# Masked key copies of two attention layers: from GpSimd to ScalarE

## What was changed

GpSimd's function for the masked copies goes. ScalarE writes them instead with one activation for each r and all four batches (`Copy`, with column r of `rmask` as the scale): self copies 0 and 1 at the end of step 6, 2 and 3 in step 7 ahead of the copy of the values, cross copies 0 to 3 at the ends of steps 11 to 14. TensorE waits for all four copies where it waited for those of its batch.

```diff
@@ GpSimd
-            def mask_keys(w, nk, done, ready, g, name, many):
-                for b in range(GROUP):
-                    gp.wait_ge(ready, at(g, name, b + 1 if many else 1))
-                    nc.gpsimd.tensor_tensor(
-                        km[w][:, b, :, 0:nk],
-                        kev[w][:, b, 0:nk].rearrange("p (o t) -> p o t", o=1).broadcast_to([P, 4, nk]),
-                        rmask[:].rearrange("p (r o) -> p r o", o=1).broadcast_to([P, 4, nk]),
-                        ALU.mult).then_inc(done, 1)
...
-                    if c is not None and k == 6:
-                        mask_keys(0, TOK, k_s, ke_s, c, "ke_s", True)
...
-                    if x is not None and k == 12:
-                        mask_keys(1, KEYS, kc_s, kce_s, x, "kce_s", False)
@@ ScalarE
+            def mask_keys(w, nk, r, done):
+                nc.scalar.activation(km[w][:, :, r, 0:nk], kev[w][:, :, 0:nk], ACT.Copy,
+                                     scale=rmask[:, r:r + 1]).then_inc(done, 1)
...
@@ first_task
                 if c is not None and k == 7:
+                    mask_keys(0, TOK, 2, k_s)
+                    mask_keys(0, TOK, 3, k_s)
                     act.wait_ge(v_p, at(c, "v_p", 1))
                     v_copy(0, psA, TOK, v_s)
@@ second_task
+                if c is not None and k == 6:
+                    act.wait_ge(ke_s, at(c, "ke_s", GROUP))
+                    mask_keys(0, TOK, 0, k_s)
+                    mask_keys(0, TOK, 1, k_s)
+                if x is not None and 11 <= k < 15:
+                    if k == 11:
+                        act.wait_ge(kce_s, at(x, "kce_s", 1))
+                    mask_keys(1, KEYS, k - 11, kc_s)
@@ TensorE, scores
-                        pe.wait_ge(k_s, at(g, "k_s", b + 1))
+                        pe.wait_ge(k_s, at(g, "k_s", 4))
...
-                        pe.wait_ge(kc_s, at(g, "kc_s", b + 1))
+                        pe.wait_ge(kc_s, at(g, "kc_s", 4))
```

## What the kernel has to compute

```python
x = x + L0_xattn(ctx, ctx, layernorm(x), ...)          # one head of 128, 120 keys
x = x + L0_ffn(layernorm(x), ...)                      # self attention, 16 heads, 128 keys;
                                                       # q, k, v weights mixed from 4 experts per batch
x = x + L1_xattn(layernorm(x), ctx, mask, ...)         # cross attention, 16 heads, 120 keys
x = x + L1_ffn(layernorm(x), ...)                      # 8 experts, the top 2 per token

# in the second and third block
q, k, v = split_heads(...)
scores = einsum('bhqd,bhkd->bhqk', q, k) / sqrt(8)     # per head
out = einsum('bhqk,bhkd->bhqd', softmax(scores), v)
```

## Where the time went without the edit

| engine | busy us | share of the span | instructions |
|---|---|---|---|
| TensorE (PE) | 1514.7 | 85% | 11835 |
| VectorE (DVE) | 1191.3 | 67% | 3397 |
| ScalarE (ACT) | 1114.0 | 63% | 2975 |
| GpSimd (POOL) | 749.0 | 42% | 1249 |
| of it the masked copies (line 654) | 126.3 | 7% | 128 (mean 1019 ns) |

### One profiled run, no edit

The page is one execution under the profiler, slowest core; times in us unless marked ns, Lnnn a source line. Parts: engine busy times, 40 slices in busy tenths (PEclk is TensorE's granted clock), DMA queues, the critical chain, the costliest instruction groups (busy, mean ns, idle before and its releaser), DMA issues.

```text
span 1780.7 us, 38503 instructions
## 1 busy us (share of the span) xinstructions
PE 1514.7 (85%) x11835; PEld 1029.6 (58%) x11835; DVE 1191.3 (67%) x3397; ACT 1114.0 (63%) x2975; POOL 749.0 (42%) x1249
## 2 busy tenths in 40 slices
PE   3487999989889899899998989899989883399998
PEld 2354565655555555556555655565656542299997
DVE  1464779788787888887777788878787753033333
ACT  1254677867777777767776767676768751155554
POOL 2213334445454444444444344545445334045555
PEclk9996899989999998989898999998989975699999
DMA  2000000000000000000000000000000001677774
GB/s 78 9 10 15 6 13 7 22 9 24 6 24 12 18 12 23 7 24 6 24 6 24 6 24 6 24 12 13 6 13 25 2 13 59 229 243 241 228 231 134
DMA packets 65767, 83.87 MB, mean 47 GB/s; under 512 B 18250, under 2 KB 35334, under 8 KB 65632
## 3 DMA queue, kind: packets, MB, share of 16 engines
q1 hardware_dynamic: 58720, 69.69, 12.3%
q0 software_dynamic: 6912, 12.75, 2.0%
HBM read 61.95 MB, written 24.10 MB: 48 GB/s over the span
## 4 chain that ended last, share of the span: by engine, by line
issue 37%; PE 27%; POOL 23%; DVE 5%; SPq 3%; ACT 2%; POOLq 1%; DMA 1%; DVEq 0%; ACTq 0%
PE psS L1241 13%; PE psA L1241 7%; POOL km L654 4%; POOL rstd L570 3%; PE psT L1483 3%; POOL XB L579 3%; POOL sorted_rows L629 2%; POOL minus L566 2%; POOL ve L567 1%; POOL prod L606 1%; PE psO L1241 1%; POOL seen L601 1%; PE psX L1241 1%; DVE nm L1089 1%; POOL rstd L559 1%
## 5 line engine op out<-in xcount | busy, mean ns | idle before, releaser
L1089 DVE TENSOR_REDUCE nm<-psS 128x4 f32<-128x512 f32 (+1 forms) x512 | 341.6, 667 | 138.8 <-PE psS L1241 107.9
L771 ACT ACTIVATE pt<-psT 128x1024 f32<-128x1024 f32 (+1 forms) x256 | 263.0, 1027 | 260.6 <-PE psT L1483 260.6
L1241 PE MATMUL psS<-km,qg 32*128 32x512 f32 (+1 forms) x1024 | 308.6, 680 | 2.7 <-DVE sd L1094 2.4
L1483 PE MATMUL psT<-ident,pr 128*128 128x128 f32 (+1 forms) x2048 | 293.7, 291 | 0.0
L784 ACT ACTIVATE pr<-psS,nm 128x128 f32<-128x128 f32 (+1 forms) x1024 | 290.9, 384 | 0.0
L1483 PEld LDWEIGHTS psT<-ident,pr 128*128 128x128 f32 (+1 forms) x2048 | 255.7, 150 | 11.9 <-issue 10.4
L566 POOL TENSOR_TENSOR minus<-zerot,mv 128x1 f32<-128x1 f32 x128 | 37.0, 289 | 421.1 <-DVE mv L954 421.1
L780 ACT ACTIVATE pr<-sd 128x512 f32<-128x512 f32 (+1 forms) x256 | 160.1, 626 | 60.2 <-DVE sd L1094 60.2
L714 POOL DMA_INDIRECT out_x<-res,where x120 | 116.5, 971 | 160.8 <-DVE res L1233 113.1
L1094 DVE TENSOR_TENSOR sd<-psS,nm 128x512 f32<-128x512 f32 (+1 forms) x256 | 172.6, 674 | 9.9
L654 POOL TENSOR_TENSOR km<-kev,rmask 128x512 f32<-128x512 f32 (+1 forms) x128 | 126.3, 1019 | 125.2 <-ACT kev L823 122.2
(11 more groups left out here) (227 smaller groups left out, 2808.0 us busy)
## 6 DMA issues: line engine op xcount, KB each, us to landing
we<-in_experts SPq DMA_DIRECT2D x120, 257.0 KB, 3.2
rw<-sorted_rows SPq DMA_DIRECT2D x60, 260.0 KB, 2.7
sorted_rows<-empty SPq DMA_DIRECT2D x29, 260.0 KB, 2.3
X<-in_x SPq DMA_DIRECT2D x16, 256.0 KB, 2.7
ctx_in<-in_ctx SPq DMA_DIRECT2D x16, 240.0 KB, 2.9
msk_in<-in_mask SPq DMA_DIRECT2D x16, 240.0 KB, 2.5
out_x<-res,where POOLq DMA_INDIRECT x120
sorted_rows<-RW,dest POOLq DMA_INDIRECT x64, 2.5
```

The source lines that it names most:

```text
L771: nc.scalar.activation(pt[n % 2][0:nk], psT[0:nk].rearrange("p a (h t) -> p (a h) t", t=P), ACT.Copy).then_inc(pt_s, 1)
L1089: nc.vector.tensor_reduce(m, src, AX_X, ALU.max, negate=True).then_inc(nm_s, 1)
L1241: return nc.tensor.matmul(out, lhsT, rhs, start=start, stop=stop, **kw)
L1483: last = nc.tensor.transpose(psT[0:nk, h // 4, (h % 4) * P:(h % 4 + 1) * P], pr[n % 2][:, h, 0:nk], ident[:])
```

## Expected

The prediction took TensorE, busy for 79.8 us of 88 us, as setting the pace. Its terms, 1.25 + 1.1 - 0.4, near 1.9 us a cycle, made 30 us over 16 cycles, 22 kept: 1811 us, range 1783 to 1845 us.

## Timing with the edit

The edit cost 2.2% of the run time.

The changed kernel takes 1835.59 us (median of four runs, 1834.08 to 1837.33), the kernel before 1794.65 us in the runs beside it: a ratio of 1.0221, with a 95% interval from 1.0142 to 1.03. It is slower; whether by 2% or more, the interval leaves open. The profiled execution took 1837.33 us, with a span of 1835.5 us. The kernel before spreads more from one execution to the next than the one after (1782.5 to 1811.37 us over all runs of this study), and its profiled execution, at 1782.5 us, was its quickest; so the two traces differ by 54.8 us where the medians differ by 40.9 us.

A forecast was written before the change was run, and what follows sets the result against it.

The forecast's parts named there:

- The work leaves an engine that doesn't set the pace and goes to one that TensorE waits for.: Whole cycle: 126.3 us leave GpSimd, which has long idle stretches; eight ScalarE operations add 5 us of work a cycle.
- Of the self copies, the first two are free, and the other two delay the copy of the values, and with it TensorE, by 1.25 us a cycle.: Step 6: two copies fit into 2.70 us of ScalarE's idle time; the other two show in full, 2 x 0.63 us.
- The cross copies cost about 1.1 us a cycle.: Steps 11 to 14, with little idle time on ScalarE: 0.3 + 0 + 0.4 + 0.4 us of delay a cycle.
- VectorE, without GpSimd's masks, gives back 0.4 us.: A VectorE operation slowed beside GpSimd's masks, which TensorE waited for, gets quicker: about 0.4 us a cycle comes back.
- The operation I named: A VectorE operation that took 0.71 us and not 0.29 us beside GpSimd's masks; the prediction said TensorE waited for it.
- Of the sum of 30 us I keep 22, as later waits will swallow some; a gap can also lower the clock.: Over 16 cycles: near 1.9 us each, 30 us, of which 22 kept; a lower TensorE clock was named as making it worse.
- 0.63 us from the exponentials of the same sizes: Time taken for each wide ScalarE operation from SBUF to SBUF; eight of them add 5 us of work a cycle.

## Looking back

### Why the prediction was right, and which of its steps failed

The direction and the range were right: 1811 us was forecast, from 1783 to 1845 us, and 1835.59 us was measured. The point lies 24.6 us too low; 5.9 us of that is the kernel before, which took 1794.65 us beside the changed one and 1788.76 us in the runs that the forecast started from. A loss of about 22 us was forecast, and 40.9 us was measured. Three of the steps that led to the forecast failed.

The main cause of the loss is two of the self copies: they stand on ScalarE ahead of the copy of the values, so that TensorE waits 1.21 us longer in each cycle, and behind that wait it runs at a lower granted clock for one or two steps.

- *The work leaves an engine that doesn't set the pace and goes to one that TensorE waits for.* Right. GpSimd's busy time fell by 125.2 us, to 623.8 us, and the kernel became slower all the same.
- *Of the self copies, the first two are free, and the other two delay the copy of the values, and with it TensorE, by 1.25 us a cycle.* Right: step 7 grew from 4.91 to 6.12 us, by 1.21 us. Two operations on ScalarE, 1.32 us together, ahead of a copy that TensorE waits for, lengthen a gap in TensorE from 0.20 to 1.41 us. With the two moved to the idle time one step ahead, and all eight still on ScalarE, the kernel took 1788.82 us (ratio to the kernel before 0.9946); with only such a delay added to the kernel before, 1843.03 us (1.0278).
- *The cross copies cost about 1.1 us a cycle.* The sizes were near (steps 12 to 14 grew by 0.76 us), but the cost did not stay. In step 15 VectorE waits for a bias that GpSimd computes behind its scatter, before and after the change, and TensorE waits for VectorE. That wait of TensorE fell from 12.3 us (13 times) to 0.3 us (twice), and the 0.76 us went into it: step 15 fell from 7.58 to 6.55 us, and with the cross copies back on GpSimd it took 7.58 us again. Some of it is given back at a lower clock in step 1 (from 5.20 to 6.45 us). With the self copies alone on ScalarE the kernel took 1842.56 us, no less than with both on ScalarE.
- *VectorE, without GpSimd's masks, gives back 0.4 us.* The operation I named did fall from 0.71 to 0.29 us, and VectorE is busy for 7.7 us less in all. But the 0.76 us that I took for a wait of TensorE are idle time of its weight load alone, and they stayed at 0.76 us. In the kernel before, four score matmuls ran from 856.64 us on for 1.13 us, and the matmul behind that load started at 857.69 us without idle time. There was nothing to give back.
- *Of the sum of 30 us I keep 22, as later waits will swallow some; a gap can also lower the clock.* This is the step that missed the size. I named the clock and left it out of the sum, and took something off instead. In steps 8 and 9, behind the gap, the mean granted clock fell from 1.00 to 0.87 and from 0.89 to 0.64, and the two steps grew by 0.87 and 1.64 us with the same work. That is twice the delay, but the trace before is of that kernel's quickest execution, so the 1.64 us are in part a difference between executions. From the medians an estimate is (40.9 - 13 x 1.21) / 13, about 1.9 us a cycle beside the 1.21 us of delay, if nothing else changed. With the gap filled by transposes that nothing uses, step 8 went back to 5.92 us at a clock of 1.00, and the kernel took 1822.6 us, 13 us less, though the delay stayed.

Levels explain the lengths: step 9 takes 4.23 us at a granted clock of 1.00 and about 7.5 us near 0.55, that is almost all at the lower of TensorE's two levels, 1.2 and not 2.4 GHz. The Trainium skill, page "TensorE: Matmul & The Clock Gate", section "HAM oscillation — how this bites in real kernels", describes a kernel in which each wait for data, there 3 to 5 us, sends the clock down again, so that the cost is paid at every turn of the loop. The trace agrees that the cost comes back in every cycle, behind waits of only 1.41 and 1.20 us: every one of the eleven full cycles after the change has a step 9 of 5.8 us or more, where three of eleven had one before.

What stays open is step 9. It follows a second wait, of 1.20 us, which all these kernels have; it lowered the clock in three of eleven cycles before, in seven of eleven with the self copies all in step 6 (in the slowest execution of that kernel), in eight of eleven with the cross copies back on GpSimd and the delay in full, and in ten of eleven with the gap filled. What decides between these was not tried.

### What to carry to other kernels

Idle time of an engine in sum says little about moving work to it: ask which operation stands directly behind the new one, and who waits for that. The same two operations cost about 2% ahead of a copy that TensorE awaited, and nothing one step earlier, in idle time that the timeline showed. When a change opens a gap in a busy TensorE, price the steps behind it at the lower clock as a term of the sum, not as a remark. And before an idle time is counted as a gain, look whether it is the matmuls that wait: here the 0.76 us belonged to the weight load, while matmuls ran.

### What I had not expected of the hardware

A gap of 1.41 us was enough to bring the granted clock down in the step behind it, though only in six of the eleven cycles (in nine of eleven with the self copies alone moved, and with the delay alone). By the estimate from the medians, more time was lost to the clock (1.9 us a cycle) than to waiting (1.21 us). Useless transposes in the gap made the kernel 13 us quicker.

A wide ScalarE operation with a column as its scale took 0.72 us in the median, where I had counted 0.63 us from the exponentials of the same sizes; in pairs, overlapped, two took 1.32 to 1.40 us. By the table in the Trainium skill, page "VectorE: DVE Perf Modes", section "The TRN2 errata — SBUF-src ops pay a fixed extra latency per instruction", (224 + 512) cycles at 1.2 GHz would be an estimated 0.61 us. That is near the 0.64 us of the exponentials of 128x512, and below the 0.74 us of the masked copies of that size (means after the change).
